# Two mixture-of-experts stages: token rows gathered by slot maps, running sums kept in memory

## The chip, the cores and the metric

The kernel runs on one core of a Trainium2 chip. A core has five engines with their own instruction streams: TensorE (PE, matrix multiplications, with its weight loads listed as PEld), VectorE (DVE), ScalarE (ACT), GpSimd (POOL) and SyncE (SP, which here only issues transfers). They meet at semaphores. SBUF is the on-chip memory, PSUM the accumulators that PE writes. The metric is the time of one execution in device microseconds.

## What is computed

The reference takes `x` (8 batches of 256 tokens, 256 channels) through two layers. Each adds a cross attention and then a feed-forward part of 8 experts (256 to 1024 to 256). The last part starts with a self attention of its own, so the kernel has three attention layers, 0, 1 and 2. Only the two expert parts matter here.

```
# after attention layer 0: every expert picks its 64 best tokens of each batch
probs = softmax(layernorm(x) @ gate_w)                  # (8, 256, 8)
top_p, top_idx = top_k(probs transposed, 64)            # (8, 8, 64)
y = gelu(layernorm(x)[top_idx] @ w1) @ w2 * top_p       # per expert
x = x + zeros.at[batch, top_idx].add(y)
...
# after attention layers 1 and 2: every token picks 2 experts, of 512 places each
top1, top2 = the two best experts of softmax(h @ wr)    # h: 2048 normed tokens
loc1, loc2 = running counts per expert; kept where loc < 512
y = (relu(buf @ w1 + b1) @ w2 + b2) * 0.8               # buf: tokens by (expert, place)
x = x + g1 * y[top1, s1] + g2 * y[top2, s2]             # g1, g2: normalised probabilities
```

In both parts an expert works on 512 rows. In the first they are 8 batches of 64 tokens, in the second up to 512 tokens from anywhere.

## The kernel before

The program has five stages, each written out engine by engine; what an engine does next is fixed by the order of its code, and semaphores hold it until its inputs are there.

Attention layer 0 comes first (`attention_rounds_0`), as a software pipeline of rounds over the 8 batches: in one round (`body(t, lp, la, ls, lc, lo)`) one batch is normed (lp), the next projected (la), the next scored (ls), the next weighed (lc) and the oldest put out (lo). The router's logits are made in the last of these steps.

The first expert part follows. DVE finds the 64 best tokens of each expert and batch (`TOPK_STEPS`) and PE turns the resulting positions into `POST`. Then, for each batch, `gather_matrix` on DVE writes a one-hot matrix GSEL, ACT stages the batch's normed rows (`stage_rows`), and PE's `gather` multiplies the two, so that the chosen rows land transposed in XINT, which holds the inputs of all experts. The expert loop on PE runs `hidden` (16 float32 matmuls of 512 columns into the four banks of PTT, ACT applies Gelu) and `outputs` (four groups of 8 matmuls of 256 columns, one for each 128 rows, `st`), with `hidden` of the next expert ahead of `outputs` of the present one. DVE copies the outputs to YALL (L1238). SP loads the weights of each expert, 2 MB.

Attention layers 1 and 2 come as one pipeline (`attention_rounds_12`). In the eight rounds in which layer 1 norms a batch (lp == 1), the first expert part is put together: SP loads that batch's positions and probabilities, broadcast to all partitions (`load_slot_rows`, 1 MB), DVE makes a weight matrix of them (`combine_weights`, L925), PE multiplies it with YALL (`combine`, L1538, two groups of four matmuls, written among the scores), and DVE adds the result to Xall (L1098) before the norm.

The second expert part: DVE picks two experts for each token and counts places with two matmuls (`PICK_STEPS` to `ROUTE_STEPS`). POOL scatters the token rows to a buffer in memory, `zbuf`, by 32 indirect transfers of 128 rows (L696). SP loads 512 rows for each expert (`load_slots`), PE turns them (`turn_inputs`, eight transposes), and the expert loop runs as in the first part, with Relu and biases. POOL scatters each expert's outputs to `gbuf` by token (L707). At the end SP loads `gbuf`, DVE weighs and adds both choices (L1338) and SP stores the output.

## Time and profile before

| | |
|---|---|
| median of 3 runs | 1379.25 us (1378.94 to 1380.98) |
| profiled execution, whole run | 1382.15 us |
| its span, first to last instruction | 1380.0 us |
| busy in the span: PE, PEld | 1132.5 us (82%), 744.8 us (54%) |
| busy in the span: DVE, ACT, POOL | 624.2, 410.7, 271.2 us |
| mean granted clock of TensorE | 0.93 of full speed |
| chain that ended last: PE, DVE, issue, DMA | 64%, 16%, 8%, 5% |
| transfers | 139.78 MB, mean 101 GB/s |

The profile is of one execution. Its table of stretches gives each engine's busy time between two points of the span. The chain of waits is followed back from the last instruction, at each step to what released it, and names the work that set the end. A group collects the instructions of one line, one operation and one shape. Two levels of TensorE's clock occur, 1.2 and 2.4 GHz; the table gives the mean that was granted in a stretch, 1.00 being 2.4. The span's stages are: attention layer 0 to about 268, top-k to 287, gather matmuls to 319.5, first experts to 540, attention layers 1 and 2 to 1060, routing to 1119, second experts to 1354, and the tail.

### The profile page before, as it was taken

The numbers are of one execution on the slowest core, as the hardware profiler recorded it, in microseconds if no ns is written. First come the engines' busy times: TensorE is split into PE (matmuls) and PEld (weight loads), VectorE is DVE, ScalarE is ACT, GpSimd is POOL, SyncE is SP. The second block draws the span as 40 slices with busy tenths as digits, with TensorE's granted clock in tenths as the row PEclk, the third lists the DMA queues.
The fourth block names the chain that finished last, engine by engine and source line by source line (L and its number), as shares of the span: only waits on it lengthen the run. The fifth ranks groups of instructions, "written<-read, shape, count | busy, mean of one in ns | idle before, by whom it ended". The sixth has DMA issues, their size and how long they took to land.

```text
span 1380.0 us, 18608 instructions
## 1 busy us (share of the span) xinstructions
PE 1132.5 (82%) x6488; PEld 744.8 (54%) x6488; DVE 624.2 (45%) x2243; ACT 410.7 (30%) x557; POOL 271.2 (20%) x215
## 2 busy tenths in 40 slices
PE   3798998669999998689899888888875059999992
PEld 2355655424676667556666665455543026667771
DVE  4578777460111012366666667876785100001014
ACT  2243453213111210234333444444532012221210
POOL 5333341000000000311221222223301621111111
PEclk9799999879999999789999999999996569999996
DMA  6744322190112253645542223432222412323415
GB/s 180 159 114 114 98 70 71 46 241 31 61 61 94 89 170 59 156 118 127 128 118 79 70 70 91 105 84 70 72 70 65 152 48 81 110 96 99 140 45 198
DMA packets 99289, 139.78 MB, mean 101 GB/s; under 512 B 15980, under 2 KB 81526, under 8 KB 99204
## 3 DMA queue, kind: packets, MB, share of 16 engines
q1 hardware_dynamic: 96132, 131.46, 34.5%
q0 software_dynamic: 3072, 7.22, 1.5%
q8 instruction: 49, 0.80, 0.3%
q14 instruction: 36, 0.29, 0.1%
HBM read 101.33 MB, written 37.92 MB: 101 GB/s over the span
## 4 chain that ended last, share of the span: by engine, by line
PE 64%; DVE 16%; issue 8%; DMA 5%; ACT 3%; POOL 3%; SPq 1%; DVEq 0%; POOLq 0%; ACTq 0%
PE PTT L1589 16%; PE PS L1600 8%; PE PS L1365 6%; PE PO L1424 5%; DVE JUNK L1067 4%; PE PM L1600 4%; PE PO L1600 4%; PE PTT L1409 4%; PE PM L1444 3%; PE PS L1388 3%; DVE MX L1062 3%; PE PTT L1559 2%; POOL expert_inputs L696 2%; PE PTT L1407 2%; ACT XINT L760 2%
## 5 line engine op out<-in xcount | busy, mean ns | idle before, releaser
L760 ACT ACTIVATE XINT<-PTT 128x1024 f32<-128x1024 f32 x160 | 160.9, 1024 | 114.1 <-PE PTT L1409 65.4
L1388 PE MATMUL PS<-STK 96*128 96x256 bf16 x768 | 142.8, 286 | 57.3 <-DVE MX L1067 26.9
L624 POOL TENSOR_TENSOR RSTD<-VE,POWH 128x2 f32<-128x2 f32 x48 | 34.3, 715 | 639.5 <-DVE VE L902 639.1
L1409 PE MATMUL PTT<-STK 99*128 99x256 bf16 (+1 forms) x768 | 137.3, 276 | 15.2 <-ACT XINT L760 11.6
L1388 PEld LDWEIGHTS PS<-STK 96*128 96x128 bf16 x768 | 56.8, 99 | 140.7 <-DVE MX L1067 57.1
L1067 DVE CUSTOM_DVE_ANT_0 JUNK<-PS,XINT 128x256 bf16<-128x256 f32 x256 | 95.4, 418 | 55.0 <-PE PS L1388 54.6
L1589 PE MATMUL PTT<-YALL,WREG 128*128 128x512 f32 x256 | 114.3, 603 | 2.4 <-issue 2.2
L1600 PE MATMUL PS<-WREG,STK 128*128 128x256 f32 x512 | 113.1, 379 | 0.0
L1589 PE MATMUL PTT<-XINT,WREG 128*128 128x512 f32 (+1 forms) x256 | 111.1, 592 | 0.8 <-issue 0.8
L1067 DVE CUSTOM_DVE_ANT_0 JUNK<-PS,YALL 128x256 bf16<-128x256 f32 x256 | 94.1, 418 | 31.4 <-issue 23.1
L1600 PEld LDWEIGHTS PS<-WREG,STK 128*128 128x128 f32 x512 | 97.3, 190 | 19.1 <-issue 6.7
L1365 PE MATMUL PS<-WREG,WQKV 128*128 128x256 f32 x384 | 93.0, 397 | 12.2 <-ACT WREG L738 9.7
L1409 PEld LDWEIGHTS PTT<-STK 99*128 99x128 bf16 (+1 forms) x768 | 73.2, 99 | 50.2 <-ACT XINT L760 20.0
L1062 DVE TENSOR_REDUCE MX<-PS 128x2 f32<-128x512 f32 x128 | 83.2, 671 | 34.3 <-PE PS L1388 34.1
L1424 PE MATMUL PO<-XINT,VA 128*32 128x256 f32 x1280 | 88.6, 396 | 0.7 <-DVE WREG L947 0.7
L1365 PEld LDWEIGHTS PS<-WREG,WQKV 128*128 128x128 f32 x384 | 74.8, 200 | 25.1 <-issue 12.5
L1221 DVE TENSOR_SCALAR DST<-cfs,FIRSTS 128x4 f32<-128x4 f32 x8 | 1.8, 229 | 188.8 <-PE PS L1600 188.8
L814 ACT ACTIVATE STK<-PTT 128x512 f32<-128x512 f32 x64 | 38.2, 597 | 156.0 <-PE PTT L1589 156.0
L1589 PEld LDWEIGHTS PTT<-YALL,WREG 128*128 128x128 f32 x256 | 48.8, 193 | 63.4 <-issue 57.0
L1238 DVE COPY YALL<-PS 64x256 f32<-64x256 f32 (+1 forms) x32 | 13.5, 422 | 151.7 <-PE PS L1600 151.5
L1589 PEld LDWEIGHTS PTT<-XINT,WREG 128*128 128x128 f32 x256 | 48.6, 190 | 59.8 <-issue 59.5
L671 POOL TENSOR_TENSOR WREG<-WREG,QKP 128x1024 f32<-128x1024 f32 x24 | 52.3, 2177 | 130.6 <-ACT QKP L722 112.0
(166 smaller groups left out, 1650.9 us busy)
## 6 DMA issues: line engine op xcount, KB each, us to landing
WREG<-in_w SPq DMA_DIRECT2D x32, 1024.0 KB, 5.9
query_key_parts<-QKP SPq DMA_DIRECT2D x24, 768.0 KB, 3.7
STK<-query_key_parts SPq DMA_DIRECT2D x96, 192.0 KB, 3.8
STK<-query_key_parts SPq DMA_DIRECT2D x96, 128.0 KB, 3.7
STK<-query_key_parts SPq DMA_DIRECT2D x96, 64.0 KB, 3.9
expert_inputs<-ZERO SPq DMA_DIRECT2D x1, 4112.0 KB, 22.3
YALL<-expert_inputs SPq DMA_DIRECT2D x8, 514.0 KB, 3.8
WREG<-in_ctxT SPq DMA_DIRECT2D x16, 256.0 KB, 3.4
```

What stands on the lines that cost most here:

```text
L671: nc.gpsimd.tensor_tensor(QKFLAT, QKFLAT, QKP[0], ALU.subtract).then_inc(g_split, 1)
L760: nc.scalar.activation(PT[lc][pr % 4].rearrange("p h a t -> p (h a t)"), PTT[pr % 2][:, :, :].rearrange("p h k -> p (h k)"), ACT.Exp).then ...
L814: ins = nc.scalar.activation(ht[:, par, f, :], src, ACT.Gelu)
L1062: ins = nc.vector.tensor_reduce(MX[:, a, 2 * hp:2 * hp + 2], bank, AX.X, ALU.max)
L1067: ins = nc.vector.tensor_tensor_reduce(out=JUNK[:, a, h], in0=bank[:, h, :], in1=BMK[t.next().par][:, 0, a, :] if ls == 0 else DECAY[:, a, :],
L1365: ins = mm(bk[:, mt * T:(mt + 1) * T], WQKV[r][:, w, a, mt * P:(mt + 1) * P], src[:, a, :], start=(a == 0), stop=(a == CT - 1))
L1388: ins = mm(bk[:, h * T:(h + 1) * T], QS[q.par][0:KSTK, 2 * hp + h, a * P:(a + 1) * P], KS[q.par][0:KSTK, 2 * hp + h, :], start=True, stop= ...
L1409: ins = mm(bk[:, a, :], KS[t.par][0:rows, 2 * pr + h, a * P:(a + 1) * P], QS[t.par][0:rows, 2 * pr + h, :], start=(lc == 2 or (lc == 1 and ...
L1424: ins = mm(PO[32 * g:32 * g + 32, 0:T], VA[t.par][:, a, 4 * j + g, :], PT[lc][(2 * j + g // 2) % 4][:, g % 2, a, :], start=(a == 0), stop= ...
L1444: ins = mm(PM[:, a * C:(a + 1) * C], OT[:, i, a * P:(a + 1) * P], WO[lo % 2][:, i, :], start=(i == 0), stop=(i == PAIRS - 1))
L1589: ins = mm(PTT[j // 2][:, j % 2, :], W1[par][:, c, f * P:(f + 1) * P], rhs, start=(c == 0), stop=(c == CT - 1))
L1600: ins = mm(bk[:, 0:C], ht[:, par, f, st * P:(st + 1) * P], W2[par][:, f, :], start=(f == 0), stop=(f == FT - 1))
```

## The change

Neither expert part goes through one-hot gathers on PE or through buffers ordered by slot any more. Both now do the same four things. A map from slot to token is made with small one-hot matmuls. POOL gathers each expert's 512 input rows from memory by that map, in four indirect transfers, into ZS, and PE turns them. POOL also gathers the running sums of the same tokens into GR, and DVE adds the weighted outputs to them. POOL scatters GR back to memory, where the next expert's gather finds it.

In the first part the memory holds one table for each pair of batches (`rows1`, `total1`, stored by SP in the rounds of attention layer 0); the map is made expert by expert with `mark`, `find` and 16 matmuls of 4 columns, one for the token and three for its probability in bfloat16 parts. After the last expert SP reloads Xall from `total1`. The rounds of layer 1 hold no combining any more. In the second part the tables are `rows2` and the output itself (`total`); the map is made by 32 matmuls of 64 columns, and the slots' gates by 32 of 96 columns behind the first expert's hidden matmuls. The expert loops are written out for all 8 experts, where three of four pairs' worth was a hardware loop before. ACT makes the turned copies in both parts, and `ZERO`, `zbuf`, `gbuf` and the slot rows go.

```diff
@@ SP
-                def next_slot_rows():
-                    if lp == 1 and z.batch(1) + 1 < NB:
-                        held(v_wct, z.n - NB + 1)
-                        load_slot_rows(z.batch(1) + 1)
...
+                if lo == 0:
+                    b = t.next(-1).batch(0)
+                    held(v_xr, b + 1)
+                    sp.dma_start(rows1[b // 2]..., XNall[:, bass.ts(b, TT), :]).then_inc(s_rows1, 16)
+                    held(v_res, b + 1)
+                    sp.dma_start(total1[b // 2]..., Xall[:, bass.ts(b, TT), :]).then_inc(s_res1, 16)
+                if lo == 2:
...
+            for st in range(ST):
+                held(s_sum[st], 16 * NE)
+                sp.dma_start(Xall[:, bass.ts(st, 2 * TT), :], total1[st]...).then_inc(s_xl[st], 16)
             attention_rounds_12(sp, body)
...
-        for g in range(4):
-            for k in range(2):
-                sp.dma_start(GOT[k][:, 4 * g:4 * g + 4, :], gbuf...).then_inc(s_got[g], 16)
...
+            held(s_base, 16 * NB)
+            held(s_ysc, 16 * ST * NE)
@@ POOL
+            def inputs_0(e):
+                if e >= 2:
+                    pool.wait_ge(p_h, use0(e - 2) + CT)
+                pool.wait_ge(v_find, e + 1)
+                for st in range(ST):
+                    gather(ZS[e % 2][:, st, :], rows1[st], ROWI1[:, j:j + 1], s_zs[e % 2][st])
+            def sums_0(e):
+                for st in range(ST):
+                    wait(pool, s_sum[st], 16 * e)
+                    gather(GR[e % 2][:, st, :], total1[st], ROWI1[:, j:j + 1], s_acc[e % 2])
+            def scatters_0(e):
+                for st in range(ST):
+                    pool.wait_ge(v_y, j + 1)
+                    scatter(total1[st], ROWI1[:, j:j + 1], GR[e % 2][:, st, :], s_sum[st])
...
+            def sums_1(e):
+                wait(pool, s_ysc, 16 * ST * e)
...
+            for e in range(NE):
+                sums_0(e)
+                if e + 2 < NE:
+                    inputs_0(e + 2)
+                scatters_0(e)
             attention_rounds_12(pool, body)
-            for k in range(2):
-                pool.wait_ge(v_rt, (FIRST_STEPS, ROUTE_STEPS)[k])
-                for i in range(NT):
-                    nc.gpsimd.indirect_dma_start(out=zbuf, ..., in_=XNall[:, i, :], ...)
+            pool.wait_ge(s_rows2, 16 * NB)
+            pool.wait_ge(v_map, 1)
+            inputs_1(0)
+            inputs_1(1)
...
@@ DVE
-            def combine_weights(z):
...
-                    nc.vector.tensor_tensor(xv, xv, PM[:, :]..., ALU.add).then_inc(v_comb, 1)
...
+                    dve.wait_ge(s_xl[z.batch(1) // 2], 16)
...
-            gather_matrix(0, 0)
-            gather_rounds(dve, gather)
+            def mark(e):
+                nc.vector.tensor_tensor(MARK[e], cst("iota")..., at..., ALU.is_equal).then_inc(v_mark, 1)
+            def find(e):
+                dve.wait_ge(p_find, e + 1)
+                nc.vector.tensor_scalar(ROWI1[:, cols], got[:, :, 0], ROWOFF[:, 0:1], None, ALU.add).then_inc(v_find, 1)
+                nc.vector.tensor_reduce(PSLOT[:, cols], got[:, :, 1:1 + NPART], AX.X, ALU.add).then_inc(v_found, 1)
+            mark(0)
+            for e in range(NE):
+                if e + 1 < NE:
+                    mark(e + 1)
+                find(e)
...
+                    if st == 0:
+                        dve.wait_ge(s_acc[par], 16 * ST * (e // 2 + 1))
+                    nc.vector.scalar_tensor_tensor(GR[par][:, st, :], bk[:, 0:C], PSLOT[:, j:j + 1], GR[par][:, st, :], ...)
...
+            nc.vector.tensor_tensor(OHH, HIGH128..., by_high(HIGHN[:, :]), ALU.is_equal).then_inc(v_high, 1)
+            for k in range(2):
+                nc.vector.tensor_tensor(HID[:, part, 1, :], OHH[:, part, :], TILE128..., ALU.mult).then_inc(v_high, 1)
+            for i in range(4):
+                nc.vector.tensor_tensor(OHL[:, part, :], LOWS..., LOWN..., ALU.is_equal).then_inc(v_low, 1)
+            dve.wait_ge(p_map, 1)
+            s.step(nc.vector.tensor_reduce(IDS[:, :], PO[:, 0:2 * HIGHS]..., AX.X, ALU.add))
+            nc.vector.tensor_scalar(ROWI[:, :], IDS[:, :], -1.0, 0.0, ALU.add, ALU.max).then_inc(v_map, 1)
...
-                        ins = nc.vector.scalar_tensor_tensor(Xall[:, i, :], GOT[k][:, i, :], G12[:, k, i:i + 1], Xall[:, i, :], ALU.mult, ALU.add)
@@ PE
-                        if pr in (1, 3) and lp == 1:
-                            combine(z, t, lo, pr // 2)
...
+            for e in range(NE):
+                pe.wait_ge(v_mark, e + 1)
+                for b in range(NB):
+                    for a in range(TT):
+                        ins = mm(bk[h:h + 64, at:at + 1 + NPART], MARK[e][:, a, b, :], INFO[:, (a * NB + b) * NE + e, :], ...)
+                ins.then_inc(p_find, 1)
...
+            def experts(first, between):
+                turn_inputs(first)
+                hidden(first)
+                between()
+                turn_inputs(first + 1)
+                for e in range(first, first + NE):
+                    if e + 1 < first + NE:
+                        hidden(e + 1)
+                    for st in range(ST):
+                        if e == NE and st == 3:
+                            pe.wait_ge(v_gate, 1)
+                        outputs(e, st)
+                        if st == 2 and e + 2 < first + NE:
+                            turn_inputs(e + 2)
+            pe.wait_ge(v_find, NE)
+            pe.wait_ge(v_found, NE)
+            experts(0, lambda: None)
...
+            experts(NE, gates)
```

On PE between top-k and the first experts, the kernel before has the gather matmuls of XST rows (in YALL) with GSEL (in YALL too), in a loop over six of the eight batches, and then the first `hidden` on XINT:

```order
L1546 MATMUL PM<-cfs,PR 64x128 x2
L1550 MATMUL PM<-cfs,YALL 128x64 x2
L1559 MATMUL PTT<-YALL 128x512 x8
...
L1559 MATMUL PTT<-YALL 128x512 x4
...
L1559 MATMUL PTT<-YALL 128x512 x4
...
L1559 MATMUL PTT<-YALL 128x512 x8
L1589 MATMUL PTT<-XINT,WREG 128x512 x32
L1600 MATMUL PS<-WREG,STK 128x256 x16
```

The changed kernel has at the same place the small matmuls of MARK with INFO (both in XINT), eight experts' worth, and then turns and `hidden` alternating:

```order
L1528 MATMUL PM<-cfs,PR 64x128 x2
L1532 MATMUL PM<-cfs,YALL 128x64 x2
L1542 MATMUL PS<-XINT 64x4 x32
L1542 MATMUL PO<-XINT 64x4 x16
L1542 MATMUL PM<-XINT 64x4 x16
...
L1555 MATMUL PTT<-cfs,YALL 128x128 x8
L1566 MATMUL PTT<-YALL,WREG 128x512 x16
L1555 MATMUL PTT<-cfs,YALL 128x128 x8
L1566 MATMUL PTT<-YALL,WREG 128x512 x16
L1577 MATMUL PS<-WREG,STK 128x256 x16
```

The gather matmuls gave way to small ones, and each expert now has eight transposes ahead of its hidden matmuls.

On SP between the first experts and attention layer 1, the kernel before issues the decay rows, the context of the first batch and the slot rows of the second (the waits in brackets are on the semaphores named):

```order
L575 DMA STK<-decay_rows 6x16x256 x4
L494 DMA WREG<-in_ctxT 128x2x256 [waits projection_written]
L477 DMA WREG<-slot_of_token 64x1024 [waits combine_weights_ready]
L477 DMA WREG<-slot_of_token 64x1024
L477 DMA WREG<-prob_of_token 64x1024 x2
L494 DMA WREG<-in_ctxT 128x2x256 [waits projection_written]
```

The changed kernel holds the context behind four reloads, each of which waits for the eight experts' scatters of its pair of batches:

```order
L543 DMA STK<-decay_rows 6x16x256 x4
L547 DMA Xall<-sums_of_batches 128x4x256 [waits expert_sums_scattered0]
L547 DMA Xall<-sums_of_batches 128x4x256 [waits expert_sums_scattered1]
L547 DMA Xall<-sums_of_batches 128x4x256 [waits expert_sums_scattered2]
L547 DMA Xall<-sums_of_batches 128x4x256 [waits expert_sums_scattered3]
L466 DMA WREG<-in_ctxT 128x2x256 [waits projection_written] x2
```

The slot rows are gone, and the context moved behind the wait for POOL's last scatters and 2 MB of loads.

On POOL in the first expert part, where the kernel before has nothing, the changed kernel has the following for one expert, in the order in which POOL must take them (the inputs are those of the expert after next):

```order
L640 DMA YALL<-sums_of_batches,ROWI 128x256 [waits expert_sums_scattered0]
L640 DMA YALL<-sums_of_batches,ROWI 128x256 [waits expert_sums_scattered1]
L640 DMA YALL<-sums_of_batches,ROWI 128x256 [waits expert_sums_scattered2]
L640 DMA YALL<-sums_of_batches,ROWI 128x256 [waits expert_sums_scattered3]
L640 DMA YALL<-normed_rows_of_batches,ROWI 128x256 [waits slot_tokens_known,hidden_bank_written]
L640 DMA YALL<-normed_rows_of_batches,ROWI 128x256 x3
L646 DMA sums_of_batches<-YALL,ROWI 512x256 [waits expert_output_read] x4
```

Each gather of sums stands behind the scatter of the same batches by the expert before.

## Rows read from the trace of the kernel before

**Rows 1.** Table of stretches (columns in its first line): top-k, two attention rounds.
```profile
core 0: us, PE busy (x) PEld busy (x) DVE busy (x) ACT busy (x) POOL busy (x), PEclk, DMA share, GB/s
...
270.00:289.00 19.00, 4.19 (x17) 3.11 (x17) 12.71 (x39) 1.92 (x4) 0.00 (x0) 0.50 0.82 265
...
630.60:661.90 31.30, 29.02 (x231) 21.07 (x231) 20.52 (x92) 12.12 (x15) 6.22 (x4) 1.00 0.52 119
...
756.40:785.00 28.60, 25.85 (x215) 18.17 (x215) 21.32 (x97) 12.12 (x15) 6.89 (x5) 1.00 0.32 84
```

**Rows 2.** Chain of waits (start, us, what): gather matmuls, first experts' ends.
```profile
288.87 29.83 PE PTT L1559 x64
319.53 27.70 PE PTT L1589 x64
...
536.69 3.47 PE PM L1600 x16
```

**Rows 3.** Chain of waits, between the first experts and full attention rounds.
```profile
542.44 7.88 DMA WREG<-in_ctxT
...
570.90 6.31 DMA STK<-query_key_parts
...
580.18 5.05 PE PM L1538 x16
```

**Rows 4.** Chain of waits, from the second routing's last scatter to the last outputs.
```profile
1113.20 2.17 DMA expert_inputs<-XNall,IDX
...
1115.43 3.75 DMA YALL<-expert_inputs
...
1119.23 1.97 PE PTT L1575 x8
...
1122.11 15.90 PE PTT L1589 x32
...
1211.69 6.91 PE PS L1600 x32
...
1240.26 6.91 PE PS L1600 x32
...
1350.10 3.47 PE PM L1600 x16
```

**Rows 5.** Timeline (start, us, engine, line, operation, idle before): routers, second routing, tail.
```profile
271.78 1.87 PE L1524 MATMUL PM<-GATE,XINT 128*128 128x8 f32 x8 [0.68 <-ACT XINT L779]
...
1060.63 0.17 DVE L1137 COPY LOG<-PM 128x16 f32<-128x16 f32 x1 [4.19 <-PE PM L1524]
...
1070.23 0.58 DVE L1299 TENSOR_TENSOR XINT<-PS,XINT 128x256 f32<-128x256 f32 x1
...
1074.87 0.98 POOL L696 DMA_INDIRECT expert_inputs<-XNall,IDX  x1 [0.30 <-issue]
...
1075.29 0.19 DVE L1329 SCALAR_TENSOR_TENSOR G<-G,SMR 128x32 f32<-128x32 f32 x1
1076.15 0.97 POOL L696 DMA_INDIRECT expert_inputs<-XNall,IDX  x1 [0.30 <-issue]
...
1353.59 0.42 DVE L1246 TENSOR_TENSOR YALL<-PM,YALL 128x256 f32<-128x256 f32 x1 [3.03 <-PE PM L1600]
1354.83 0.97 POOL L707 DMA_INDIRECT outputs_by_token<-YALL,DSTI  x1 [2.48 <-DVE YALL L1246]
```

**Rows 6.** Groups by line (busy us, mean ns | idle before): small matmuls, long DVE operation.
```profile
L1524 PE MATMUL PM<-GATE,XINT 128*128 128x8 f32 x128 | 17.2, 262 | 1.8 <-ACT XINT L776 1.1 <-ACT XINT L779 0.7
...
L925 DVE SCALAR_TENSOR_TENSOR WREG<-WREG,cfs 128x1024 f32<-128x1024 f32 x8 | 10.2, 1278 | 12.6 <-DMA WREG<-prob_of_token 12.6
```

**Rows 7.** Line 907 on DVE: count, shortest/median/longest ns, first and last start.
```profile
L907 DVE TENSOR_SCALAR XNall<-XINT,MV,RSTD x16: 398/654/1762, 880.7 to 1056.0; 128x256 f32<-128x256 f32 x16
```

**Rows 8.** Transfer issues by names: count, KB each, median us to landing.
```profile
STK<-query_key_parts SPq DMA_DIRECT2D x96, 192.0 KB, 3.8
...
XINT<-outputs_by_token SPq DMA_DIRECT2D x8, 512.0 KB, 8.3
```

More of the change, by code:

```diff
@@ L269, in bass_two_layer_cross_attention_moe @@
         TMP = carve(XINT, 5632, 2, NT, NE)
-        GOT = [carve(XINT, 4096 * w, NT, C) for w in range(2)]
+        OHH = carve(XINT, 0, TILES, HIGHS, dt=BF16)
+        HID = carve(XINT, 512, TILES, 2, HIGHS, dt=BF16)
+        HGT = carve(XINT, 1536, TILES, NPART, HIGHS, dt=BF16)
+        OHL = carve(XINT, 6144, TILES, P, dt=BF16)
         WQKV = [sb(f"WQKV{r}", [P, 3, CT, C]) for r in range(2)]
@@ new lines, in scatter @@
+            def scatter(table, rows, in_, done):
+                nc.gpsimd.indirect_dma_start(
+                    out=table, out_offset=bass.IndirectOffsetOnAxis(ap=rows, axis=0), in_=in_, in_offset=None,
+                    bounds_check=table.shape[0] - 1, oob_is_err=False).then_inc(done, 16)
+            def inputs_0(e):
[3 more added lines that the diff above has]
+                for st in range(ST):
+                    j = ST * e + st
+                    gather(ZS[e % 2][:, st, :], rows1[st], ROWI1[:, j:j + 1], s_zs[e % 2][st])
@@ L800, in _, with turned @@
-            stage_rows(0, 0)
-            gather_rounds(act, gather)
-            def hidden(m, par, layer):
-                e = 2 * m + par
+            part = lambda i: INFO[:, :, 1 + i]
+            act.wait_ge(v_topk, 5)
+            nc.scalar.copy(part(0), PR[:, :, :, :].rearrange("p a b e -> p (a b e)")).then_inc(a_topk, 1)
+            act.wait_ge(g_part, 1)
+            nc.scalar.copy(part(1), REST).then_inc(a_topk, 1)
+            def turned(e):
+                par = e % 2
+                for c in range(CT):
+                    j = (USES * par + c) % 4
+                    act.wait_ge(p_h, use0(e) + c + 1)
+                    src = PTT[j // 2][:, j % 2, :]
+                    if e < NE:
+                        ins = nc.scalar.copy(ZT[par][:, c, :], src)
+                    else:
+                        ins = nc.scalar.activation(ZT[par][:, c, :], src, ACT.Identity,
+                                                   bias=LNP[:, 3, c:c + 1], scale=LNP[:, 2, c:c + 1])
+                    ins.then_inc(a_h, 1)
@@ L839, in _ @@
             nc.scalar.activation(PRR, PRR, ACT.Exp).then_inc(a_rt, 1)
-            def first():
-                turned(NE // 2, 0)
-                hidden(NE // 2, 0, 1)
-                turned(NE // 2, 1)
-            expert_rounds(act, first, step(1), 1)
+            act.wait_ge(v_high, 1)
+            nc.scalar.activation(HID[:, :, 0, :], OHH, ACT.Identity, scale=cst("token")[:, 0:1]).then_inc(a_high, 1)
+            experts(NE)
         @block.vector
         def _(dve):
-            nc.vector.memset(ZERO[:, :], 0.0)
             c = Steps(dve, v_const, 0)
@@ L1070, in score @@
                     ins.then_inc(v_bank, 1)
-                if lp == 1 and not (first and z.n == NB):
-                    combine_weights(z)
                 score(0, 0)
```

583 lines of the change are left out of this document (252 added, 331 removed).

## The prediction

> **What bounds the kernel now.** I read the table of stretches first, then the chain of waits in order of time, then the timeline where the chain leaves TensorE (PE). The chain shows four kinds of stretch. In the two expert stages PE never stops: the first lasts from 319.53 to 540.2, 27.6 us an expert [rows 2], and an expert of the second takes 28.57 (1211.69 to 1240.26) [rows 4]. In the attention rounds PE shares the path with VectorE (DVE): a round of the second attention layer takes 31.30 with PE busy for 29.02, the first round after it, which combines nothing any more, 28.60 with 25.85 [rows 1]. Ahead of the first stage 64 gather matmuls hold the path from 288.87 to 319.53 [rows 2]. And there are two stretches without PE: the second routing, where 32 scatters on GpSimd (POOL), 1.28 us apart, lie between the logits and the first expert (1060.63 to 1122.11) [rows 4, 5], and the tail from the last outputs (1350.10 + 3.47 = 1353.6) to the end at 1380.0 [rows 4, 5]. The change touches all of these. I sum against the profiled execution (span 1380.0, whole run 1382.15) and take the difference off the median of the runs, 1379.25.
>
> **A. Into the first expert stage.** Gone: 64 gather matmuls and their staging, 30.7 us on the path [rows 2]. New, from the same point (the first mark takes as long as the first two selection matrices): eight times a mark on DVE (1024 elements, 1.28 as the 128x1024 row [rows 6]) and two small DVE operations (about 0.2 each, as the 0.19 row [rows 5]) against 16 small matmuls on PE. DVE's loop is 1.28 + 0.4 + two handovers, about 2.0. PE's is dearest to guess: nearest are the router's matmuls of 8 columns, 17.2 us / 128 = 0.134 each on average [rows 6], 1.87 / 8 = 0.23 right ahead of this place [rows 5], where the granted clock is 0.50, the lower of the two levels (1.2 GHz) [rows 1]. Those load 128 columns of 4 bytes, these 64 of 2 bytes. 16 x 0.134 = 2.15; 16 x 0.23 = 3.7. I take 2.3 an expert, 18.4 in all, to 307.3. Behind it: 0.4 for the last find, eight transposes at 1.97 and ScalarE's copy at 0.91 (both as before the second stage, 1119.23 to 1122.11 [rows 4]), so the first hidden matmul starts at 310.6 instead of 319.5: **-8.9**, from -11.3 (at 2.0) to +2.3 (at 3.7). The first rows' gathers (4 x 1.28 behind the first find, landing about 2.2 [rows 4, 5]) are there by 301 and hidden.
>
> What DVE and POOL do to each other is shown twice. A normalisation that takes 0.398 alone took 1.762 at worst, while POOL ran an elementwise operation [rows 7]; but a DVE operation with two inputs in SBUF took 0.19 right inside an indirect issue of POOL (1075.29, within 1074.87 to 1075.84), and the issues kept their pitch [rows 5]. So I charge nothing for indirect issues beside DVE. By the skill the sum would come out as in rival 1.
>
> **B. The first expert stage gets turns.** Eight transposes and two copies an expert, as the second stage has now. So it should last what the second stage lasts, from first hidden matmul to last output: 1353.6 - 1122.1 = 231.5 [rows 4] instead of 540.2 - 319.5 = 220.7 [rows 2]: **+10.8**, which includes the second stage's slow first hidden matmuls (15.90) and seven turns. The bound below is seven turns at 28.57 - 27.6, +7; above, +13. What else is new hides under PE: DVE's accumulation takes the place of two copies; POOL issues 12 indirect DMAs an expert, 12 x 1.28 = 15.4 of 28.6 [rows 5]. The longest loop (last output, DVE 0.5, POOL 0.8, landing 2.2, gather 1.0, landing 2.2) is 7 us, where PE needs a whole expert less three output groups and a turn, 28.6 - 3 x 3.47 - 1.0 = 17.2, to the next expert's first output. In the second stage all four scatters must land first and two DVE operations run: 1.0 + 0.8 + 2.2 + 0.5 + 4 x 1.28 + 2.2 = 12. If that cover went, see rival 3.
>
> **C. Between the first experts and attention.** The combining matmuls of batch 0 go, but SyncE (SP) now waits for the last scatter of each pair of batches and reloads 2 MB, and the context load that PE waits for is queued behind that. Now it is issued at 542.44 and lands 7.88 later, beside 1 MB of slot rows [rows 3]. After, the last scatter has landed 0.5 + 0.8 + 2.2 = 3.5 behind the last output, and four loads of 512 KB go ahead of the context. Eight such loads, issued together, land in a median of 8.3 [rows 8], so four in 4 to 6; with two issues at 0.4 the context lands some 9 to 11 behind the last output, now 550.3 - 540.2 = 10.1. I take **+1.5**, from -1 to +6 (a full 8.3 and a slow scatter). The rows for batch 0's norm are the first of the four loads.
>
> **D. First stack loads.** They landed in 6.31 beside the slot-row broadcasts [rows 3], against a median of 3.8 [rows 8]; the broadcasts go: **-2.4** (0 at worst).
>
> **E, F. Combining.** The third combining round stands whole on the chain, **-5.05** [rows 3]. The next five rounds lose 16 matmul records on PE, a 1.28 weight operation [rows 6] and an addition on DVE. The price of a round without them is the 28.60 row, which even has one more norm on DVE: 5 x (31.30 - 28.60) = **-13.5** [rows 1]; bounds 2.0 (DVE next in line) and 3.2 (the whole PE difference, 29.02 - 25.85), -10 to -16. The stores of normed rows and sums (512 KB a round, at the end of SP's round) replace no wait and sit behind all stack loads: 0.
>
> **G. Second routing.** Unchanged to LOC, 1070.23 + 0.58 = 1070.8 [rows 5]. Then on DVE: one addition, a product and a sum over 128x256 (0.42 each, as the row at 1353.59), five small operations at 0.2, OHH 1.28, two halves of HID 1.28 together, four OHL at 1.28: 10.1 with gaps, 1081.0. PE follows the four parts; its last eight matmuls take 1.9 at 0.23 each: 1082.9. Two small DVE operations: 1083.4. POOL starts 0.8 later (as 1354.01 to 1354.83) and issues four gathers, the last at 1088.1, landed 2.2 later; five transposes and ScalarE, 1.2 + 0.9: 1092.5 instead of 1122.1: **-29.5**. The unknown is how a gather into SBUF lands: 2.17 (scatter), 3.75 (plain load) [rows 4], 6.31 at worst [rows 3], so -31 to -25.
>
> **H. Gate matmuls.** 32 between the first hidden matmuls and the second turn, at 0.134: **+4.3**, from +2 to +7.5 (at 0.23). DVE's part (ten small operations, three of 1.28) hides under the 15.90 of hidden matmuls.
>
> **I. Tail.** Now 26.4. After: two operations of 0.42 on DVE with their gaps, 0.8 to POOL, landing 2.2, some 4.1 [rows 4, 5]: **-22.3**. The reload of 4 MB, the weighting and the store of 2 MB are gone, since the sums are scattered into the output itself.
>
> **Sum.** -8.9 + 10.8 + 1.5 - 2.4 - 5.05 - 13.5 - 29.5 + 4.3 - 22.3 = -65. 1379.25 - 65 = **1314 us**; the profiled span would be 1315.
>
> **Rival 1, the lock.** Marks and gather issues take turns in the find stage: 8 x 1.28 + 12 x 0.97 + 8 x 0.7 = 27.4 instead of 18.4, so 1323. For it: the 1.762 row [rows 7]. Against: the 0.19 inside an issue [rows 5].
>
> **Rival 2, rounds bound elsewhere.** Without the combining matmuls the five rounds wait on DVE and ScalarE and give only 1 us each: 1314 + 8.5 = 1323. For it: PE idled 2.3 of 31.3 and 2.75 of 28.6. Against: the 28.60 round.
>
> **Rival 3, late sums.** Each expert's sums can be gathered only when the last expert's scatters have landed. If both landings take the 7.88 of a loaded queue [rows 3], the second stage's loop is 12 + 11 = 23 and PE waits 5 to 6 us an expert, 8 x 5 = 40: 1354. Against: 17.2 us of cover.
>
> **Rival 4, slower.** Only scatters are shown; a gather's issue could be dearer. POOL needs 12 issues an expert: from 28.6 / 12 = 2.4 us each it sets the pace, from (28.6 + 65 / 16) / 12 = 2.7 us the kernel is slower than before; at 3.2 each expert takes 38.4 and the kernel 1314 + 16 x 9.8 = 1471. Against: 1.28 in all 32 rows [rows 5].
>
> **How the numbers follow.** Forecast 0.66, rival 1 0.10, rival 2 0.10, rival 3 0.09, rival 4 0.05. All good ends together give 1299, all bad ends 1345; rivals 3 and 4 (0.14) are left out, with a little of the far ends: 1301 to 1338. Only a difference of over 0.2% (2.8 us) can be told from no change: faster 0.94, same 0.01, slower 0.05.
>
> **What would show it.** First hidden matmul near 310 of the new span, the second stage's first some 32 us behind the last logits (now 61.5); rounds of 28.6 between the stages; experts at 28.6 in both stages with no PE wait on a gather; under 6 us from last output to end. Wrong if the accumulation's wait for gathered sums shows as PE idle, if POOL is busy for over 24 us an expert, or if the 16 small matmuls take over 4 us.

## The result and the profile after

| | before | after |
|---|---|---|
| median of the runs, us | 1380.12 (1378.94 to 1382.25, 4 runs) | 1319.39 (1317.69 to 1320.66, 4 runs) |
| profiled execution, span (whole run) | 1380.0 (1382.15) | 1318.3 (1320.66) |
| granted clock of the profiled execution | 0.93 | 0.93 |

The changed kernel takes 0.9558 of the time (95% interval 0.9540 to 0.9575), 60.7 us less. The prediction was 1314 (1301 to 1338), so the sum was 5 us too hopeful. Its parts missed by more, in both directions, so that the total came this near is in part luck: A gave 9.7 more than forecast, beyond its own bounds (-11.3 to +2.3), and pays for C, H and I, which together came 13.5 dearer. This table splits the two profiled executions at the same eight places; the letters are the terms of the prediction. A stretch of one execution is good to some 3 us only: with the same code up to there, the first gather of the first stage is issued between 289.75 and 292.66 in the eleven profiled executions of the changed kernel and its variants (run 10 is left out, which changes this place).

| stretch | before | after | difference | predicted |
|---|---|---|---|---|
| A: start to first hidden matmul | 319.53 | 300.97 | -18.6 | -8.9 |
| B: to the last output | 220.7 | 230.7 | +10.0 | +10.8 |
| C: to the first projection of layer 2 | 10.3 | 15.3 | +5.0 | +1.5 |
| D, E: to the projection of batch 2 | 50.2 | 42.5 | -7.7 | -7.45 |
| F: the five rounds that combined, and one more | 184.3 | 171.2 | -13.1 | -13.5 |
| the last attention layer, to the last logits | 275.7 | 276.0 | +0.3 | 0 |
| G: to the first hidden matmul of the second stage | 61.5 | 31.8 | -29.7 | -29.5 |
| H: the second stage, to its last output | 231.5 | 237.6 | +6.1 | +4.3 |
| I: to the end | 26.4 | 12.3 | -14.1 | -22.3 |
| sum | 1380.0 | 1318.3 | -61.7 | -65 |

**Into the first stage.** The timeline of the changed kernel, from one find to the first hidden matmuls (start, us, engine, line, operation, idle before); [rows 2] had the gather matmuls here:

```profile
294.51 1.00 POOL L640 DMA_INDIRECT YALL<-normed_rows_of_batches,ROWI  x1 [0.30 <-issue]
...
294.54 0.59 PE L1542 MATMUL PS<-XINT 128*64 128x4 bf16 x16 [0.74 <-DVE XINT L1192]
...
294.62 1.21 DVE L1192 TENSOR_TENSOR XINT<-cfs,POST 128x1024 bf16<-128x1024 f32 x1
295.75 0.21 DVE L1199 TENSOR_SCALAR ROWI<-PS,ROWOFF 128x4 uint32<-128x4 f32 x1
295.81 1.00 POOL L640 DMA_INDIRECT YALL<-normed_rows_of_batches,ROWI  x1 [0.30 <-issue]
...
295.88 0.59 PE L1542 MATMUL PO<-XINT 128*64 128x4 bf16 x16 [0.75 <-DVE XINT L1192]
...
298.26 1.94 PE L1555 MATMUL PTT<-cfs,YALL 128*128 128x128 f32 x8 [0.45 <-DVE ROWI L1199]
```

Sixteen small matmuls take 0.59 us, and VectorE (DVE) sets the pace: a mark and two reads every 1.34 us (one expert's matmuls start at 294.54, the next's at 295.88), while TensorE (PE) idles 0.75.

**Between the first stage and layer 2**, the timeline; it answers to the context load of [rows 3]:

```profile
531.66 0.48 DVE L1217 SCALAR_TENSOR_TENSOR YALL<-PM,PSLOT,YALL 128x256 f32<-128x256 f32 x1 [2.97 <-PE PM L1577]
...
532.91 0.98 POOL L646 DMA_INDIRECT sums_of_batches<-YALL,ROWI  x1 [0.76 <-DVE YALL L1217]
533.98 6.65 SPq L547 DMA_DIRECT2D Xall<-sums_of_batches  x4
540.72 0.97 SPq L466 DMA_DIRECT2D WREG<-in_ctxT  x2
541.67 0.75 DVE L904 BATCH_NORM_STATS2 STATS<-Xall 128x6 f32<-128x256 f32 x2 [9.13 <-DMA Xall<-sums_of_batches]
...
544.73 1.08 PE L1463 MATMUL PS<-cfs,WREG 128*128 128x128 f32 x4 [13.12 <-issue]
...
546.87 6.45 PE L1371 MATMUL PS<-WREG,WQKV 128*128 128x256 f32 x16 [1.05 <-DMA WREG<-in_ctxT]
```

SP holds the fourth reload, and the context behind it, until the last scatter has landed. The chain of waits (start, us, what) shows how long that took:

```profile
532.91 7.29 DMA sums_of_batches<-YALL,ROWI
```

**The rounds** (table of stretches; its columns are the first line of [rows 1], whose two rounds these are):

```profile
616.90:646.00 29.10, 27.18 (x216) 18.99 (x215) 18.72 (x90) 12.13 (x15) 6.23 (x4) 0.94 0.37 92
732.10:760.60 28.50, 25.77 (x215) 18.09 (x215) 21.21 (x97) 12.13 (x15) 6.88 (x5) 1.00 0.30 85
```

**The second stage** in the chain of waits of the changed kernel (start, us, what): the four one-hot operations and the gather on the way in, the gate matmuls, and one expert of the steady run; [rows 4] answer to it.

```profile
1051.67 4.55 DVE XINT L1310 x4
...
1062.39 3.68 DMA YALL<-normed_rows,ROWI
...
1083.78 1.36 PE PM L1616 x32
...
1146.64 6.15 DMA YALL<-in_b
...
1153.61 7.13 PE PTT L1566 x16
1160.74 6.91 PE PS L1577 x32
```

The bias load now stands on the chain at every expert of the steady run; in the kernel before it did so once, behind the first expert's outputs (4.61 from 1170.51). There an expert took 28.57, with PE idle for some 0.2 of it; now six experts take 177.2 (1101.16 to 1278.32), 29.53 each.

**The end.** The line of the closing barrier, of the changed kernel and below it of the kernel before (count, shortest/median/longest ns, first and last start):

```profile
L174 POOLq DRAIN  x1: 10605/10605/10605, 1307.5 to 1307.5; - x1
L174 SPq DRAIN  x1: 7/7/7, 1311.4 to 1311.4; - x1
```

```profile
L186 POOLq DRAIN  x1: 6372/6372/6372, 1354.7 to 1354.7; - x1
...
L186 SPq DRAIN  x1: 13/13/13, 1379.8 to 1379.8; - x1
```

SP has seen the last scatter landed at 1311.4, 5.4 us behind the last output. The program then waits until 1318.1 for GpSimd's (POOL's) drain. It began at 1307.5, before the last two scatters were issued, and ended 8.2 us behind the end of the last issue (1308.88 to 1309.86). Before, the drain ran from 1354.7 to 1361.1, under the reload of the outputs.

### The profile page after: what moved, and what is told of

The parts are those of the page before. It is cut to its first block, busy times and chain, and to the rows that moved or that the text cites. A ratio compares the mean times of both kernels' runs of the same rounds, so it can differ in the third digit from the quotient of the medians.

```text
span 1318.3 us, 18361 instructions
## 1 busy us (share of the span) xinstructions
PE 1099.5 (83%) x6530; PEld 725.7 (55%) x6552; DVE 599.6 (45%) x2176; ACT 412.3 (31%) x560; POOL 405.0 (31%) x352
## 4 chain that ended last, share of the span: by engine, by line
PE 59%; DVE 19%; issue 8%; DMA 7%; ACT 4%; POOL 1%; SPq 1%; POOLq 0%; DVEq 0%; ACTq 0%
PE PTT L1566 14%; PE PS L1577 7%; PE PS L1371 6%; PE PO L1430 6%; DVE JUNK L1070 6%; PE PTT L1415 4%; PE PM L1577 4%; PE PO L1577 4%; PE PM L1450 3%; DVE MX L1065 3%; PE PS L1394 3%; DMA YALL<-in_b 3%; ACT XINT L779 2%; DVE WREG L950 2%; PE PS L1379 2%
## 5 line engine op out<-in xcount | busy, mean ns | idle before, releaser
L1566 PE MATMUL PTT<-YALL,WREG 128*128 128x512 f32 x512 | 228.5, 603 | 8.7 <-ACT STK L837 5.0
L1566 PEld LDWEIGHTS PTT<-YALL,WREG 128*128 128x128 f32 x512 | 98.2, 193 | 130.0 <-issue 117.9
L1217 DVE SCALAR_TENSOR_TENSOR YALL<-PS,PSLOT,YALL 128x256 f32<-128x256 f32 x16 | 7.7, 483 | 168.7 <-PE PS L1577 159.8
L837 ACT ACTIVATE STK<-PTT,YALL 128x512 f32<-128x512 f32 x64 | 42.0, 688 | 96.8 <-DMA YALL<-in_b 56.2
L1227 DVE TENSOR_TENSOR YALL<-PS,YALL 128x256 f32<-128x256 f32 x16 | 6.8, 424 | 143.4 <-PE PS L1577 143.4
L950 DVE STREAM_TRANSPOSE WREG<-PO 128x256 f32<-128x256 f32 x96 | 42.9, 447 | 54.3 <-PE PO L1430 53.0
```

Of the source, the lines that this page charges most:

```text
L837: ins = nc.scalar.activation(ht[:, par, f, :], src, ACT.Relu, bias=B1S[par][:, f:f + 1])
L950: nc.vector.transpose(OQ[:, g % 2, :], PO[:, 0:T]).then_inc(v_ot, 1)
L1566: ins = mm(PTT[j // 2][:, j % 2, :], W1[par][:, c, f * P:(f + 1) * P], ZT[par][:, c, :], start=(c == 0), stop=(c == CT - 1))
```

## The experiments

Each median is set against the kernel before on the same chip: 1380.24 in the runs of the first four, 1381.46, 1381.34 and 1381.70 later. The changed kernel's own is 1319.39, ratio 0.9558. Where a run is said to be so much less or more, its median is set against this 1319.39, which is from another chip; the kernel before differs by up to 1.6 us between the chips, so less than some 2 us says nothing by itself.

**1. The hidden bias early.**

```
-  s_b12 = [sem(f"expert_biases_loaded{r}") ...]
+  s_b1 = [sem(f"hidden_biases_loaded{r}") ...]; s_b2 = [sem(f"output_biases_loaded{r}") ...]
   sp.dma_start(W1[par], ...)
+  held(a_h, use0(e - 1))
+  sp.dma_start(B1S[par], b1[e - NE]).then_inc(s_b1[par], 16)
...
-  sp.dma_start(B1S[par], b1[e - NE]).then_inc(s_b12[par], 16)
   sp.dma_start(B2B[par], ...)
```

> In the second stage the hidden bias of expert e is loaded one expert earlier, right behind W1 of that expert, as soon as ScalarE has read the tile for expert e-2; the output bias stays where it is and has a count of its own. Nothing is left out. Theory (the second stage's period grew from 28.57 to 29.53 us because ScalarE waits for the hidden bias, which lands 5.1 to 6.2 us after its issue, and TensorE then waits 0.86 us for a bank): ScalarE's wait for that load goes away, the period falls to about 28.5 us, the median falls by 6 us, to about 1313. Rival (the waits only show a slower period that has another cause, the running sums' gathers and scatters beside the matmuls): ScalarE's wait moves to another releaser, the period stays at 29.5 us and the median within 1.5 us of 1319.4.

1314.44 (1309.62 to 1316.26), ratio 0.9517 (0.9498 to 0.9537): 5.0 less. One expert in its chain of waits:

```profile
1129.95 6.91 PE PS L1580 x32
1136.86 3.45 PE PO L1580 x16
1140.31 0.87 PE PTT L1558 x8
1141.19 3.46 PE PM L1580 x16
1144.64 13.73 PE PTT L1569 x32
```

PE alone, 28.42 a period. The theory holds; one word of it does not. What ScalarE (ACT) waited for was not the 4 KB hidden bias but a count that it shares with the 128 KB output bias, which ACT does not read: the chain's 5.79 from 1176.56 is that second load.

**2. W1 held back again**, until the first output of two experts earlier, about where the kernel before issued it.

```
   held(p_h, use0(e - 1) if e % NE else 0)
+  held(v_y, ST * (e - 2) + 1 if e >= NE + 2 else 0)
   sp.dma_start(W1[par], ...)
```

> The biases stay where they are; in the second stage the load of W1 of expert e waits for the first output tile of expert e-2, which is where the kernel before issued it (its load of the expert's input rows stood ahead of it on SP and waited for that). Nothing is left out. Theory of the cause (with the input rows' loads gone from SP, W1 of the next expert is issued 1.1 us behind the biases instead of 10 us ahead of the next W2, and its 1 MB shares the DMA engines with them): the biases land in 4.6 to 5.2 us again, the period falls to about 28.6 us, the median falls by 5 to 6 us, to about 1314. Rival (the biases are late because of W2 ahead of them and the scatters of GpSimd beside them, which this leaves as they are): landing still 5.5 us or more, period 29.3 to 29.6, median within 1.5 us of 1319.4.

1314.33 (1312.45 to 1316.59), ratio 0.9523 (0.9508 to 0.9538): 5.1 less, with the biases where they were. Transfer issues in the second stage (count, KB each, median us to landing), first the changed kernel, then this one:

```profile
YALL<-in_b SPq DMA_DIRECT2D x6, 128.0 KB, 5.8
```

```profile
YALL<-in_b SPq DMA_DIRECT2D x6, 128.0 KB, 4.9
```

The kernel before had 4.6, and a mean period of 28.7 here stands against its 28.57. So the cause is this: SP's loads of the input rows were also what held W1 back. With them gone, 1 MB starts half a microsecond behind the output bias and the two share the engines. The rival (scatters) falls.

**3. The last hidden layer later, second stage.**

```
-  if e + 1 < first + NE:
+  late = e == 2 * NE - 2
+  if e + 1 < first + NE and not late:
       hidden(e + 1)
   for st in range(ST): ... outputs(e, st) ...
+  if late:
+      hidden(e + 1)
```

> Second stage only: the last expert's hidden layer is computed behind the outputs of the expert before it instead of ahead of them, so that the last expert's sums can be gathered under 14 us of matmuls. Nothing is left out. Theory (the sums of the last expert are late because nothing covers their gathers, but TensorE does not wait for them: the last scatter is issued 1.3 to 1.7 us later than the last output allows; TensorE pays about 1.1 us for ScalarE's last activation; GpSimd's drain at the end of the program, 10.6 us from 1307.5, may shorten with scatters 3.4 us apart instead of 1.3): VectorE's wait of 7.54 us for the sums is gone, the last scatter is issued 0 to 1 us earlier, the median falls by 0 to 3.5 us. Rival (the lack of cover is what the whole missing 8 us of the end is): the median falls by 7 to 8 us, to about 1312.

1319.34 (1317.14 to 1323.08), ratio 0.9560 (0.9542 to 0.9579): nothing. The timeline and the closing barrier of this kernel:

```profile
1307.56 0.98 POOL L646 DMA_INDIRECT out<-YALL,DSTI  x1 [2.47 <-DVE YALL L1231]
```

```profile
L174 POOLq DRAIN  x1: 9443/9443/9443, 1307.3 to 1307.3; - x1
```

The wait of 7.54 for the last sums is gone, the last scatter goes out 1.3 earlier, and the drain still ends 8.2 us behind it (1316.7 against 1308.5). Late sums were worth that 1.3 at most. The rival, that they were all of the missing 8 us, falls.

**4. The context early.**

```
-  if lp is not None and lp < 2:
+  if lp is not None and lp < 2 and not (lp == 1 and z.n == NB):
...
+  held(p_h, use0(NE - 1))
+  sp.dma_start(CTX[0], ctxT[0]...).then_inc(s_ctx[0], 16)
   held(p_y, ST * NE)
```

> Only the load of the context of the first batch of the second layer is moved on SP: ahead of the wait for the last outputs of the first stage, behind the last read of the W1 tile that it overwrites, so that it is no longer behind the four loads of the sums. Nothing is left out. Theory (the context and the turned rows are both late there: the rows of batch 0, whose load of the sums lands at 541.67, are turned on TensorE at 544.73 to 545.81 and stand ahead of the projection anyway): the first projection starts at 546.0 instead of 546.87 and the median falls by about 1 us. Rival (the context, which lands at 546.74, is what the stage lost 3.5 us to): the median falls by 3 to 5 us.

1315.95 (1313.58 to 1317.60), ratio 0.9528 (0.9515 to 0.9541): 3.4 less, which is the rival's size and not my 1 us. From the last output's DVE operation to the second layer's next matmuls it is 18.9 us (533.52 to 552.40) instead of 21.5 (531.66 to 553.16). The timeline of this kernel, its first 16 projection matmuls and the next ones:

```profile
547.62 4.94 PE L1373 MATMUL PS<-WREG,WQKV 128*128 128x256 f32 x16
...
552.40 1.89 PE L1381 MATMUL PS<-WQKV,WREG 128*128 128x256 f32 x8
```

Of these 2.6 us only 1.1 are an earlier start, 14.1 behind that operation instead of 15.2, and that is what I had expected. The other 1.5 are TensorE's clock: the 16 matmuls take 4.94 instead of 6.45, because they go from 0.43 to 0.21 apart after six of them, and in the changed kernel only after twelve (granted 0.82 from 549.0 to 552.6 here, 0.50 from 547.0 to 550.0 there). Here PE ran without a stop from its transposes at 546.74 on, there it had idled 1.05 for the context; that this idle time is what delayed the clock is not shown. So the rival's size is there, but not its cause alone.

**5. The context early, and the sums of batch 0 first.** In addition to run 4:

```
+  load_sums(0)              # Xall batch by batch, s_xl a count for each
   held(p_y, ST * NE)
   ... decay rows ...
-  for st in range(ST): ... sp.dma_start(Xall[:, bass.ts(st, 2 * TT), :], ...)
+  for b in range(1, NB): load_sums(b)
```

> As the run with the early context, and in addition the sums come back to Xall batch by batch (eight loads of 256 KB instead of four of 512 KB), that of batch 0 first, ahead of the loads of the decay rows. Nothing is left out. Theory (what ends last at the start of the second layer is the load of the sums of batch 0, which in the changed kernel is issued at 533.98, behind six small loads, shares the DMA engines with two more of its kind and lands at 541.67): it is issued near 532, lands near 535.5, the rows are turned near 538.5 instead of 544.73, the second projection starts 8 to 9 us earlier than in the changed kernel against the last output, and the median falls by 8 us against 1319.4, by 5 to 6 against the run with the early context alone. Rival (the scatter that lands in 7.29 us, the fourth, holds all that follows, whichever load comes first): the median stays where the early context alone had it, 1315 to 1317.

1310.79 (1308.89 to 1314.94), ratio 0.9498 (0.9478 to 0.9517): 8.6 less than the changed kernel. The timeline of this kernel:

```profile
532.29 0.37 SPq L543 DMA_DIRECT2D Xall<-sums_of_batches  x1
...
535.11 0.75 DVE L911 BATCH_NORM_STATS2 STATS<-Xall 128x6 f32<-128x256 f32 x2 [1.40 <-DMA Xall<-sums_of_batches]
...
538.17 1.09 PE L1470 MATMUL PS<-cfs,WREG 128*128 128x128 f32 x4 [5.38 <-issue]
...
544.72 1.89 PE L1386 MATMUL PS<-WQKV,WREG 128*128 128x256 f32 x8
```

The load lands in under 3 us instead of 7.7, and the fourth scatter, still in flight, holds nothing up. The theory holds.

**6. The gate matmuls three times** (`for j in [j for _ in range(3) for j in range(TILES)]`).

> The 32 matmuls that spread the gates over the slots are made three times, each time from an emptied bank, so that 64 more of the same kind stand in the same place of TensorE's row; the result is the same. Theory (such a matmul of a 128x128 bf16 weight tile and 96 columns costs TensorE 42 ns at full clock, as 1.36 us for 32 in the changed kernel): the median rises by 2.7 us, 2.5 to 3.5. Rival (the price of the prediction, 0.134 us each): it rises by 8.6 us.

1321.66 (1317.53 to 1325.82), ratio 0.9568 (0.9546 to 0.9590): 2.3 more, within the spread of the runs of the theory's 2.7 and far from 8.6. In the trace 96 start between 1082.1 and 1086.1: 42 ns each.

**7. Without the last four scatters**, so that the last expert's sums do not reach the output.

```
-      scatters_1(e)
+      if e + 1 < NE:
+          scatters_1(e)
...
-  held(s_ysc, 16 * ST * NE)
+  held(s_ysc, 16 * ST * (NE - 1))
+  held(v_ys, ST * NE)
```

> The four scatters of the last expert's sums are left out, and SP waits at the end for VectorE's last sum instead of for them: the rows of the last expert do not reach the output. VectorE's last sum ends at 1306.9 in the changed kernel, the last indirect DMA is then the gather issued at 1300.82. Theory (the end of the program waits for GpSimd's drain, which ends some 8.2 us behind its last indirect DMA: 1318.1 against 1309.86): the drain ends near 1310.0, and the span falls by 8.2 us. Rival (a fixed time of about 7 us stands behind whatever ends last): the span ends 7 us behind 1307.2, near 1314, and falls by 4 us.

1311.04 (1306.64 to 1316.67), 8.35 less. This profiled execution reached its last outputs 4.2 us later than the changed kernel's, so only distances compare. The drain still ends last, at 1314.0, 7.9 behind the end of the last gather; from the last output's DVE operation to the end it is 4.0 us instead of 12.3. SP is done at 1311.3 and the program at 1314.2, so a fixed 7 us behind whatever ends last is out: the end waits for POOL's drain, which was the theory.

**8. Together**: runs 1 and 5, and run 3's edit in the first stage (`late = e == NE - 2`).

> Together: the hidden biases one expert earlier in the second stage, the context early and the sums of batch 0 first, and in the first stage the last expert's hidden layer behind the outputs of the expert before it, so that its sums are gathered and its scatters issued under matmuls and the sums of the first batches can be loaded before the last output. Nothing is left out. Theory (the three are in different places of one chain and add): 5.5 us from the biases, 8 from the loads, 1.1 us lost to ScalarE's last activation and 3 to 6 us more from the earlier scatters: 1300 to 1304. Rival (the last expert's hidden layer moved costs what it gives, as in the second stage, where it gave 0.0): 1305 to 1307.

1301.31 (1298.60 to 1306.84), ratio 0.9428 (0.9409 to 0.9448): 18.1 less than the changed kernel, where runs 1 and 5 add up to 13.6. The sums of batch 0 are now reloaded at 525.65, under the last outputs, and the second half of the projection starts 9.7 us behind the last output's DVE operation (532.19 to 541.88) instead of 11.9. This beats both kernels.

**9. The sums gathered twice.**

```
   wait(pool, s_ysc, 16 * ST * e)
...
+  for st in range(ST):
+      gather(SPARE[:, st, :], total, ROWI[...], s_acc[e % 2])
   for st in range(ST):
       gather(GR[e % 2][:, st, :], total, ...)
```

> Second stage: ahead of each expert's four gathers of sums stand four more of the same rows into a spare tile, which VectorE also waits for. The result is the same. In the changed kernel the last gather of sums is issued at 1189.22, lands 2.7 us later at about 1192.0, and the first output of that expert ends on TensorE at 1193.8: a margin of 1.9 us; the four more take 5.2 us of GpSimd, so the sums come 3.4 us late with each expert. Theory (late sums delay VectorE and the scatters, but TensorE meets a bank that is not free only if VectorE is later than the 14 us of hidden matmuls): VectorE waits 3 to 4 us for the sums of every expert, the steady period of 29.53 us grows by less than 0.5 us, the end moves by up to 5 us for the last expert, which has no cover: 1321 to 1328. Rival (the rival of the prediction that late sums stop TensorE): every microsecond of lateness shows, the period grows by 3 us or more and the median by 25 to 30. GpSimd's drain, if its length goes with the count of indirect DMAs in the program (5.3 us behind the last of 64 in the kernel before, 8.2 behind the last of 192): 8.9 us with 32 more; if not, 8.2.

1332.25 (1326.06 to 1340.75), ratio 0.9630 (0.9604 to 0.9656): 12.9 more, between the two. The waits of this kernel in the steady run (engine, line, waited for: us, times, longest):

```profile
PE PTT L1559 <- DMA YALL<-normed_rows,ROWI: 9.1, 7, 1.7
PE PTT L1570 <- ACT STK L841: 4.8, 6, 1.0
```

Neither theory had the place. PE waits not for late sums but for the next inputs, whose gathers stand behind the sums in POOL's row. In three of the five experts where PE stops so, it costs clock too: behind the stop of 1.68 at 1180.64, 0.76 is granted between 1180 and 1187, and an output group takes 5.30 instead of 3.62. A period is 32.2, 2.6 more. And the drain ends 3.9 us behind the last scatter, not 8.9: its length does not grow in proportion with the count. In this profiled execution, the slowest of the five, six periods (15.8) and the last expert's sums, which no matmuls cover (some 5), less the 4.3 of the shorter drain, come to 16.8 us; the median rose by 12.9.

**10. The slot matmuls twice** (`for a in [0, 1, 0, 1]`).

> The matmuls that look up the first stage's slots are made twice for each expert, 32 instead of 16, each pass from an emptied bank; the result is the same. Theory (VectorE's marks and reads set the pace of that stage, 1.34 us an expert, and 16 of these matmuls take 0.59 us): 32 take 1.2 us, still under 1.34, the first turn of inputs starts 0.6 us later with the last expert's matmuls and the median rises by 0 to 1 us. Rival (TensorE sets the pace, as the prediction had it): the pace becomes 1.9 us or more and the median rises by 4 to 5 us.

1318.57 (1316.31 to 1321.10), ratio 0.9546 (0.9529 to 0.9563): no difference. 32 take 1.04 us, the pace stays 1.34 (starts at 293.85 and 295.19), and PE's idle time per expert shrinks from 0.75 to 0.30. DVE sets it.

**11. The combined kernel with 32 spare gathers in the first stage.**

```
+  pool.wait_ge(v_found, NE)
   for e in range(NE):
...
+      spare = (6, 6, 5, 5, 5, 5, 0, 0)
+      for k in range(spare[e]):
...
+          gather(SPARE[:, k, :], rows1[0], ROWI1[:, k % ST:k % ST + 1], s_spare)
       scatters_0(e)
+  pool.wait_ge(s_spare, 16 * sum(spare))
```

> The combined kernel with 32 more indirect gathers that nobody reads, into a spare tile, on GpSimd in the first six experts of the first stage, where it waits 10.7 us of each expert for the outputs: 224 indirect DMAs in the program as in the kernel with the sums gathered twice, but with the second stage and the end as in the combined kernel. The result is the same. Theory (the length of GpSimd's drain goes with the number of indirect DMAs that the program has issued by then, though not in proportion: 5.3 us behind the last for 64, 7.9 for 188, 8.2 for 192, 3.9 for 224): the drain ends 3.9 us behind the last indirect DMA, the median falls by 4.3 us, to about 1297. Rival (the length goes with what stands close before the end, the gathers and scatters of the last expert, which are as in the combined kernel): 8.2 us, the median stays within 2 us of 1301.3.

1300.50 (1300.08 to 1305.88), ratio 0.9422 (0.9400 to 0.9445), as run 8. The drain ends 8.2 us behind the last scatter (1303.2 against 1295.05), so the count alone does not set it either. It also shows that six more issues an expert cost nothing there: POOL's row in the first stage has that room.

## Why the prediction was right, and where it was wrong

**Right in size: B, D and E, F, G.** B came 0.8 below its term, F 0.4 from the price that the 28.60 round gave, G 0.2 from its own. Single executions cannot tell these differences from none. G's inside was less exact: the gather landed in 3.68 where I had 2.2, 1.0 of that because its issue lasted 1.97 instead of 1.00 (rival 1 below), and the front of the chain made up for it. Rival 2 (rounds bound elsewhere) falls with F: the five rounds lost 13.1.

**A, mis-sized (term "16 x 0.134", 2.3 us an expert).** The price of a router matmul, whose 128x128 weights are of 4 bytes, does not hold for a 128x64 tile of 2 bytes with four columns: 37 ns at the same granted clock of 0.50. PE's loop, which I took as the pace, is half of DVE's (run 10), and both are under the 2.0 that I had as DVE's bound, since a mark takes 1.21 and hides the handover. 8 x (2.3 - 1.34) = 7.7 of the 9.7 us that this came out better. **H is the same step**: 42 ns against 0.134 (run 6), 1.4 instead of 4.3. It does not show in the table's +6.1, because something else came in.

**H's stretch, a step that was missing.** I counted what the change adds to SP (stores) and not what it takes away from it. The loads of the input rows did more than load: their wait spaced SP's row. Without them W1 moves onto the biases, and PE stops 0.86 us in each expert. Runs 1 and 2 give it back, 5 us either way, by two edits that have only this in common.

**C, mis-sized (+1.5, measured +5.0, within its bounds).** I had the last scatter landed 3.5 behind the last output and the context 9 to 11 behind it. The scatter took 7.29 to land where I had 2.2, and the context, behind it on SP, landed 15.1 behind the last output (546.74 against 531.66). The sums of batch 0 do not hang behind that scatter: their reload was issued at 533.98, behind six small loads, and landed 7.7 later, beside the next two. Runs 4 and 5 show what the two are worth, 3.4 for the context, with the clock in it, and 5.2 more for the order of the reloads, together more than the term had lost.

**I, the step that failed (4.1 us from last output to end, "under 6 us").** The landing and SP's wait were priced well: SP was done 5.4 us behind the last output. POOL's drain was not in the sum. Run 7 shows that it is what ends last. The row was there in the trace of before, 6.37 us, hidden under the reload; by it alone (5.3 us behind the last scatter) the term would have been some 4 us dearer. Part of the step too is "17.2 us of cover" for the loop of sums: the last expert has no next hidden layer, and its sums came 7.54 late for DVE. That cost 1.3 (run 3); with the 6.9 that SP stands at the closing barrier it makes up the 8.2 by which this term was too cheap.

**Rival 1, the lock, falls for the find stage, by luck more than by my reason.** The first two marks, with POOL idle, take 1.22 each; those beside indirect issues take 1.21 to 1.24, and from the second gather on the issues there come 1.30 to 1.32 apart. But each of these gathers began 0.02 to 0.15 ahead of its mark. It is otherwise where DVE's operation came first. The timeline of the second routing (the first row is three operations, the third from 1062.27 to 1063.48):

```profile
1059.99 3.49 DVE L1343 TENSOR_TENSOR XINT<-XINT,GPART 128x1024 bf16<-128x1024 bf16 x3
...
1062.39 1.97 POOL L640 DMA_INDIRECT YALL<-normed_rows,ROWI  x1 [0.30 <-issue]
...
1064.66 1.00 POOL L640 DMA_INDIRECT YALL<-normed_rows,ROWI  x1 [0.30 <-issue]
```

The gather that began 0.12 into the third operation, with 1.09 of it left, lasted 1.97 instead of 1.00, and so it did in all eleven variants (1.96 to 1.97). Beside L1231, which also reads two inputs from SBUF, a gather with 0.37 of it left lasted 1.25 (1194.43). The Trainium skill, "SBUF — State Buffer", section "SBUF: two separate sides", has such a DVE operation and a GpSimd operation that reads SBUF lock one another out, and whichever starts first blocks the other for its whole instruction. (What the prediction adds on descriptors, that section says of VectorE's two-port mode.) This case's trace agrees where DVE is first; where the issue is first it does not, as the marks then lose at most 0.02, and the measurement decides. The row of 0.19 that I held against the lock had the issue first, so it could not speak for the other order, and charging nothing was right in A only by the order in which the two came; in G it was 1.0 short.

**Rival 3, late sums, falls as it was put**, but with little to spare. The loop took more than the 12 us that I gave it, of which 10 lie behind the last scatter's issue: from that issue (1177.21) to the next gather 8.0, since that scatter lands beside 2 MB of weights, then 3.98 to the last gather's issue and 2.7 to its landing, 14.7. Against the 16.6 to the first output (1193.8 on PE) 1.9 us of cover are left; at run 1's shorter period DVE once waits 0.5 for it. What fails first when that cover goes is not the sums but the inputs behind them (run 9).

**Rival 4, dear issues, falls**: a gather's issue keeps a pitch of 1.30, as a scatter's.

## What to carry to other kernels

Before a transfer is taken off a queue, look at what its wait was holding back: the next transfer moves up, and may land on one that an engine waits for. Price a small matmul by one with the same weight tile and element size, and ask which engine sets the pace of the loop before choosing the price. Where two engines were seen side by side at no cost, look at which of them had started first: the other order has a price of its own. For the end of a program read the closing barrier of the kernel before: a drain that other work hides there is on the path once that work is gone.

## What was not expected of the hardware

- GpSimd's drain at the end lasts beyond its last indirect DMA by 8.2 us in the changed kernel and in runs 1 to 6, 8, 10 and 11, 7.9 in run 7, 5.3 in the kernel before and 3.9 in run 9. Neither the count of indirect DMAs (224 in runs 9 and 11 alike) nor the spacing of the last scatters (run 3) sets it. What does stays open.
- A scatter of the same 128 rows lands in 2.1 to 2.7 us in most places, in some 7 beside both weight loads of an expert (2 MB), and in 4.4 to 4.8 where run 2 leaves one of them (W2, 1 MB) beside the same scatter; the wait behind it takes that in full.
- An indirect issue is held by a DVE operation with two inputs in SBUF that is already running: 0.97 longer with 1.09 of it left, 0.25 with 0.37 left. One that began 0.04 to 0.09 into such an operation was not (0.99 to 1.03).
- Sixteen matmuls with 128x64 bf16 weights and four columns take 0.59 us at a granted clock of 0.50.
